# Routed expert blocks: each answer one round later, W1 and W3 in two cast tables with a gather and a wait each

**Trace summary.** One profiled execution on the slowest core, in us unless ns is written; L12 is line 12 of the kernel. 1 busy time (PEld: TensorE's weight loads), 2 busy tenths in 40 slices (PEclk: granted clock), 3 DMA queues, 4 the chain that ended last, 5 costly groups with the idle time before them and its releaser, 6 DMA issues.

```text
span 873.5 us, 12088 instructions; the slowest of 8 cores (859.0 to 873.5 us)
## 1 busy us (share of the span) xinstructions
PE 737.3 (84%) x4046; PEld 337.3 (39%) x4046; DVE 379.3 (43%) x635; ACT 247.7 (28%) x414; POOL 267.5 (31%) x304
## 2 busy tenths in 40 slices
PE   1467899999799999899895799489889889879983
PEld 1332333334445444444452354235445434333331
DVE  5865734437655467442131132113223213235767
ACT  2567413354441421122221133123222223220000
POOL 0480000000011300043464355335556545306431
PEclk9879999999999999999998899989999999989997
DMA  9999999999989999999679988983983988777997
GB/s 262 258 153 108 110 119 108 108 109 121 144 117 168 137 140 114 108 203 239 147 254 245 196 231 250 245 174 106 254 209 97 277 200 265 180 160 256 306 307 310
DMA packets 54107, 163.64 MB, mean 187 GB/s; under 512 B 19817, under 2 KB 19945, under 8 KB 49440
## 3 DMA queue, kind: packets, MB, share of 16 engines
q0 software_dynamic: 39136, 115.45, 74.2%
q1 hardware_dynamic: 10368, 33.25, 10.7%
q10 hardware_dynamic: 4544, 14.16, 4.4%
HBM read 328.50 MB, written 66.58 MB: 452 GB/s over the span
## 4 chain that ended last, share of the span: by engine, by line
PE 57%; DMA 22%; DVE 9%; issue 7%; ACT 3%; POOL 2%; DVEq 0%; SPq 0%; ACTq 0%; POOLq 0%
DMA fmA<-w,hbuf 9%; PE psH L542 7%; PE psA L542 6%; PE psB L542 6%; DMA warena<-w,hbuf 6%; DMA fmA<-y_dr,hbuf 5%; PE psG L542 5%; PE psC L554 4%; PE psD L555 4%; PE psD L542 3%; PE psE L561 3%; PE psF L692 2%; DMA biasf<-biases 2%; PE psH L693 2%; PE psC L732 2%
## 5 line engine op out<-in xcount | busy, mean ns | idle before, releaser
L410 POOL DMA_DIRECT2D warena<-sw x2 | 1.1, 548 | 221.8 <-PE psE L561 221.8
L1481 DVE TENSOR_TENSOR hbuf<-psH,scr 128x512 bf16<-128x512 f32 x23 | 15.9, 692 | 113.8 <-PE psH L542 59.2
L554 PE MATMUL psC<-fmA,hbuf 128*128 128x512 bf16 x124 | 47.9, 386 | 13.8 <-DMA fmA<-w,hbuf 10.2
L1481 DVE TENSOR_TENSOR hbuf<-psB,scr 128x512 bf16<-128x512 f32 x24 | 16.6, 692 | 95.5 <-PE psB L542 72.4
L429 POOL DMA_INDIRECT stage<-ln_dr,hbuf x24 | 24.1, 1006 | 106.3 <-DVE hbuf L1446 57.5
L1046 ACT COPY hbuf<-psE 128x1024 bf16<-128x1024 bf16 x47 | 47.9, 1019 | 26.3 <-PE psE L561 9.3
L1067 ACT ACTIVATE scr<-psG 128x512 f32<-128x512 f32 x23 | 13.7, 597 | 140.8 <-PE psG L542 102.6
L502 POOL DMA_INDIRECT fmA<-y_dr,hbuf x32 | 34.3, 1070 | 58.1 <-DMA y_dr<-pPT 24.1
L555 PE MATMUL psD<-fmA,hbuf 128*128 128x512 bf16 x124 | 48.0, 387 | 0.0
L561 PE MATMUL psE<-idbf,stage 128*128 128x128 bf16 x304 | 26.4, 237 | 20.7 <-DVE stage L1132 20.7
L1067 ACT ACTIVATE scr<-psA 128x512 f32<-128x512 f32 x24 | 14.3, 597 | 102.0 <-PE psA L542 83.8
(11 more groups left out here) (386 smaller groups left out, 1741.1 us busy)
## 6 DMA issues: line engine op xcount, KB each, us to landing
w_bf<-w13a POOLq DMA_DIRECT2D x64, 448.0 KB, 77.8
y_dr<-hbuf SPq DMA_DIRECT2D x16, 512.0 KB
y_dr<-pPT SPq DMA_DIRECT2D x16, 512.0 KB
out<-xres ACTq DMA_DIRECT2D x16, 512.0 KB
y_dr<-scr SPq DMA_DIRECT2D x15, 512.0 KB
warena<-sw POOLq DMA_DIRECT2D x3, 2048.0 KB, 17.4
xres<-x_in SPq DMA_DIRECT2D x4, 1024.0 KB, 24.9
xres<-x_in ACTq DMA_DIRECT2D x3, 1024.0 KB, 19.1
```

Of the source, the lines that this page charges most:

```text
L554: e.matmul(pc, l, rc[i], start=opens, stop=closes)
L1481: e.tensor_tensor(hrow, hidden_bank(s, 1)[:, :], bsil, ALU.mult).then_inc(*dve.tick("hm", s))
```

**Starting point.**

| what | value |
|---|---|
| time, median of 3 runs | 869.27 us (868.13 to 870.61) |
| the profiled execution's own time | 875.08 us |
| its span, slowest core (core 1) | 873.5 us |
| spans of the eight cores | 859.0 to 873.5 us |
| granted TensorE clock, mean by core | 0.945 to 0.952 |
| TensorE busy | 737.3 us, 84% of the span |
| GpSimd busy | 267.5 us, 31% |
| chain that ended last | PE 57%, DMA 22%, DVE 9%, issue 7% |

**Computes.**

```python
x = x + attention(layernorm(x))            # causal, distance-weighted, one head of 64 features
xf = layernorm(x)                          # 2048 tokens x 1024 per core
biased = xf @ gate_w.T + expert_bias       # 16 experts
topk_idx = top_k(biased, 2)                # gatew: the two sigmoid scores, normalised
for e in range(16):
    h = silu(xf @ w1[e].T + b1[e]) * (xf @ w3[e].T + b3[e])      # 1024 -> 512
    y = y + gatew[:, e:e+1] * (h @ w2[e].T + b2[e])              # 512 -> 1024
hs = silu(xf @ sw1.T + sb1) * (xf @ sw3.T + sb3)                 # shared expert, width 1024
x = x + y + hs @ sw2.T + sb2
```

**Modification.** The order of a round changes on TensorE: tokens of block s+1 transposed, W1 product, W3 product, answer of block s-2, then the transposes of block s-1's hidden rows. ScalarE and VectorE follow this order, and the loop has one round more at its end. The bf16 table is split in two, W1 (4096 columns) and the cast part of W3 (3072 columns); the W1 gather is issued after the W1 product of the lane's block and has its own semaphore, the W3 gathers follow the W3 product, and TensorE waits for W3 only ahead of the W3 product. The W2 gather of block s+1 follows the answer of block s-2. GpSimd issues five gathers per block. The fills of the gate rows on VectorE come ahead of the last blocks' products.

```diff
@@ -118,7 +118,8 @@
     out = nc.dram_tensor("out", [N, D], F32, kind="ExternalOutput").ap()
     W = {k: nc.dram_tensor(k, shp, F32, kind="ExternalInput").ap() for k, shp in WEIGHT_SHAPES.items()}
 
-    w13_bf = nc.dram_tensor("w13_bf", [NE * 128, AHEAD], BF16, kind="Internal").ap()
+    w1_bf = nc.dram_tensor("w1_bf", [NE * 128, 4096], BF16, kind="Internal").ap()
+    w3_bf = nc.dram_tensor("w3_bf", [NE * 128, AHEAD - 4096], BF16, kind="Internal").ap()
     ln2_dr = nc.dram_tensor("ln2_dr", [N, D], BF16, kind="Internal").ap()
     y_dr = nc.dram_tensor("y_dr", [NSLOT, D], F32, kind="Internal").ap()
 
@@ -400,9 +401,12 @@
             return ap.rearrange("p (a b) -> p a b", b=2048)
 
         def cast_ahead(x):
-            for c0 in range(0, AHEAD, AHEAD // AHEAD_DMAS):
-                c1 = c0 + AHEAD // AHEAD_DMAS
-                e.dma_start(out=w13_bf[x * 128:(x + 1) * 128, c0:c1], in_=W["w13a"][x * 128:(x + 1) * 128, c0:c1]
+            rows = slice(x * 128, (x + 1) * 128)
+            for c0 in range(0, 4096, 2048):
+                e.dma_start(out=w1_bf[rows, c0:c0 + 2048], in_=W["w13a"][rows, c0:c0 + 2048]
+                            ).then_inc(landed("ahead"), 16)
+            for c0 in range(0, AHEAD - 4096, 1536):
+                e.dma_start(out=w3_bf[rows, c0:c0 + 1536], in_=W["w13a"][rows, 4096 + c0:5632 + c0]
                             ).then_inc(landed("ahead"), 16)
 
         def cast_shared(half):
@@ -430,14 +434,20 @@
                                  in_offset=bass.IndirectOffsetOnAxis(ap=gidx[:, b:b + 1], axis=0),
                                  bounds_check=lim, oob_is_err=False).then_inc(landed(f"xg{s % NX}"), 16)
 
-        def gather_hidden(s):
+        def gather_w1(s):
             b, lane = block_of(s), s % LANES
-            e.indirect_dma_start(out=W13[lane][:, 0:AHEAD], out_offset=None, in_=w13_bf,
+            e.indirect_dma_start(out=W13[lane][:, 0:4096], out_offset=None, in_=w1_bf,
                                  in_offset=bass.IndirectOffsetOnAxis(ap=widx[:, b:b + 1], axis=0),
-                                 bounds_check=lim, oob_is_err=False).then_inc(landed(f"w13_{lane}"), 16)
+                                 bounds_check=lim, oob_is_err=False).then_inc(landed(f"w1_{lane}"), 16)
+
+        def gather_w3(s):
+            b, lane = block_of(s), s % LANES
+            e.indirect_dma_start(out=W13[lane][:, 4096:AHEAD], out_offset=None, in_=w3_bf,
+                                 in_offset=bass.IndirectOffsetOnAxis(ap=widx[:, b:b + 1], axis=0),
+                                 bounds_check=lim, oob_is_err=False).then_inc(landed(f"w3_{lane}"), 16)
             e.indirect_dma_start(out=W13[lane][:, AHEAD:8192], out_offset=None, in_=W["w13b"],
                                  in_offset=bass.IndirectOffsetOnAxis(ap=widx[:, b:b + 1], axis=0),
-                                 bounds_check=lim, oob_is_err=False).then_inc(landed(f"w13_{lane}"), 16)
+                                 bounds_check=lim, oob_is_err=False).then_inc(landed(f"w3_{lane}"), 16)
 
         def gather_output(s):
             b, lane = block_of(s), s % LANES
@@ -456,7 +466,8 @@
         e.wait_ge(*dve.of("widx"))
         e.wait_ge(landed("ahead"), 16 * AHEAD_DMAS * NE)
         e.wait_ge(*pe.of("sh3", 0, 3, 3))
-        gather_hidden(0)
+        gather_w1(0)
+        gather_w3(0)
         gather_output(0)
         e.wait_ge(*dve.of("b13", 1))
         e.memset(xg[2], 0.0).then_inc(*pool.tick("xz", 2))
@@ -465,11 +476,13 @@
         gather_x(2)
         gather_x(3)
         e.wait_ge(*pe.of("sh3", 1, 1, 3))
-        gather_hidden(1)
+        gather_w1(1)
+        gather_w3(1)
         e.wait_ge(*pe.of("sh3", 1, 2, 3))
         gather_output(1)
         e.wait_ge(*pe.of("sh3", 1, 3, 3))
-        gather_hidden(2)
+        gather_w1(2)
+        gather_w3(2)
         gather_output(2)
         e.wait_ge(*pe.of("btr", 0))
         gather_x(4)
@@ -478,11 +491,14 @@
                 e.wait_ge(*pe.of("btr", s + 1))
                 gather_x(s + 5)
             if s + LANES < NBLK:
+                e.wait_ge(*pe.of("bh", s, 0))
+                gather_w1(s + LANES)
+            if s + LANES < NBLK:
                 e.wait_ge(*pe.of("bh", s, 1))
-                gather_hidden(s + LANES)
-            if 1 <= s and s - 1 + LANES < NBLK:
-                e.wait_ge(*pe.of("by", s - 1))
-                gather_output(s - 1 + LANES)
+                gather_w3(s + LANES)
+            if 2 <= s and s - 2 + LANES < NBLK:
+                e.wait_ge(*pe.of("by", s - 2))
+                gather_output(s - 2 + LANES)
             if s == NBLK - 3:
                 e.wait_ge(*pe.of("bh", s, 1))
                 e.dma_start(out=pieces(SW2), in_=pieces(W["sw2"])).then_inc(landed("sw2"), 16)
@@ -806,10 +822,12 @@
         def block_hidden(s, w):
             w13, bank = W13[s % LANES], hidden_bank(s, w)
             if w == 0:
-                e.wait_ge(landed(f"w13_{s % LANES}"), 32 * (s // LANES + 1))
+                e.wait_ge(landed(f"w1_{s % LANES}"), 16 * (s // LANES + 1))
                 e.wait_ge(*act.of("xtev", s))
                 if s >= 2:
                     e.wait_ge(*dve.of("hm", s - 2))
+            else:
+                e.wait_ge(landed(f"w3_{s % LANES}"), 32 * (s // LANES + 1))
             b = block_of(s)
             group(bank[:, :], [(hot3[0:NBIAS_ROWS, b:b + 1].broadcast_to([NBIAS_ROWS, 128]),
                                 b13[0:NBIAS_ROWS, w * 512:(w + 1) * 512])], final=False)
@@ -844,23 +862,20 @@
         block_transpose(0)
         e.wait_ge(*dve.of("shm", 31))
         e.wait_ge(*dve.of("b13", 1))
-        for s in range(NBLK + 1):
+        for s in range(NBLK + 2):
+            if s + 1 < NBLK:
+                block_transpose(s + 1)
+            elif s < NBLK + 1:
+                turn_gates(0 if s < NBLK else 2)
             if s < NBLK:
                 block_hidden(s, 0)
-            if s >= 1:
-                hidden_transpose(s - 1)
-            if s < NBLK:
-                if s + 1 < NBLK:
-                    block_transpose(s + 1)
-                else:
-                    turn_gates(0)
                 block_hidden(s, 1)
-            else:
-                turn_gates(2)
             if s == NBLK - 1:
                 turn_gates(1)
-            if s >= 1:
-                block_out(s - 1)
+            if s >= 2:
+                block_out(s - 2)
+            if 1 <= s <= NBLK:
+                hidden_transpose(s - 1)
         turn_gates(3)
 
         e.wait_ge(landed("sw2"), 16)
@@ -1060,20 +1075,20 @@
 
         xt_evict(0)
         e.wait_ge(*dve.of("b13", 1))
-        for s in range(NBLK):
-            e.wait_ge(*pe.of("bh", s, 0))
-            if s >= 1:
-                e.wait_ge(*dve.of("hm", s - 1))
-            e.activation(bsil, hidden_bank(s, 0)[:, :], AF.Silu).then_inc(*act.tick("bsi", s))
-            if s >= 1:
-                ht_evict(s - 1)
+        for s in range(NBLK + 1):
             if s + 1 < NBLK:
                 xt_evict(s + 1)
             else:
-                gates_evict(0)
-        gates_evict(1)
-        ht_evict(NBLK - 1)
-        gates_evict(2)
+                gates_evict(0 if s < NBLK else 2)
+            if s < NBLK:
+                e.wait_ge(*pe.of("bh", s, 0))
+                if s >= 1:
+                    e.wait_ge(*dve.of("hm", s - 1))
+                e.activation(bsil, hidden_bank(s, 0)[:, :], AF.Silu).then_inc(*act.tick("bsi", s))
+            if s == NBLK - 1:
+                gates_evict(1)
+            if s >= 1:
+                ht_evict(s - 1)
         gates_evict(3)
         for g in range(NTT):
             e.wait_ge(*dve.of("yadd2", g))
@@ -1472,19 +1487,19 @@
             e.tensor_copy(ybuf[s % NY][:, 0:512], pc[:, :]).then_inc(*dve.tick("yev0", s))
             e.tensor_copy(ybuf[s % NY][:, 512:1024], pd[:, :]).then_inc(*dve.tick("yev", s))
 
-        for s in range(NBLK + 1):
+        for s in range(NBLK + 2):
+            if s == NBLK - 1:
+                e.memset(gateT[0][0:32, :], 1.0).then_inc(*dve.tick("gone0"))
+                e.wait_ge(*pe.of("btr", NBLK - 1))
+                e.memset(gateT[1][0:32, :], 1.0).then_inc(*dve.tick("gone"))
+            if s >= 2:
+                evict_y(s - 2)
             if s < NBLK:
                 e.wait_ge(*act.of("bsi", s))
                 e.wait_ge(*pe.of("bh", s, 1))
                 if s >= 1:
                     e.wait_ge(*pe.of("htr", s - 1))
                 e.tensor_tensor(hrow, hidden_bank(s, 1)[:, :], bsil, ALU.mult).then_inc(*dve.tick("hm", s))
-            if s == NBLK - 1:
-                e.memset(gateT[0][0:32, :], 1.0).then_inc(*dve.tick("gone0"))
-                e.wait_ge(*pe.of("btr", NBLK - 1))
-                e.memset(gateT[1][0:32, :], 1.0).then_inc(*dve.tick("gone"))
-            if s >= 1:
-                evict_y(s - 1)
 
         def shared_out(ts):
             pc, pd = ybanks(ts)
```

**Forecast.** TensorE and the DMA queue were taken to bound the routed blocks in turn. Burst stalls -12, loop end -2 and GpSimd +2 us summed to -12 us, from 869 to 857 us, between 847 and 869 in 8 cases of 10.

**After the run.** New time over old: 1.0082, so slower.

| what | before | after |
|---|---|---|
| median of 22 runs each, us | 871.48 | 880.73 |
| ratio after / before, 95% interval | | 1.0082 (1.0055 to 1.0109) |
| the profiled execution's own time, us | 875.08 | 881.08 |
| its span, slowest core, us | 873.5 (core 1) | 879.5 (core 7) |
| GpSimd busy, us | 267.5 | 311.7 |

A forecast was written before the change was run, and what follows sets the result against it.

The forecast's parts named there:

- A round without a stall: Routed blocks with weights there: TensorE practically full, 6.29 us per round, 47 rounds about 296 us; reordering gains nothing.
- Weights earlier by 3 us in each burst: W1 and W3 get 3 us more slack per burst; some five bursts gain 2 to 3 us each, about 12 us.
- a full DMA queue passes part of the gain on to W2: In the bursts, stalls shrink but don't vanish, since part of the gain passes to W2's wait; no separate size.
- The gate rows, filled earlier: At the loop's end, TensorE's 4.16 us wait for the gate rows goes, as VectorE fills them earlier.
- the extra round: At the loop's end, one more round gives back some 2 us, leaving a net gain of 2 us there.
- it has no room left, but hardly sets the pace; 2 us lost: GpSimd's five gathers take 6.3 us against a 6.29 us round; 2 us counted lost.
- The counter-case of the prediction: GpSimd falls behind, 47 rounds lose 14 us, time about 873 us; chance of slower by over 0.3%: 0.13.

The follow-up runs named there:

- two different five-gather kernels: Changed kernel with core c computing sequence (c + 4) % 8, slowest core 882.2 us; kernel before with two tables, five gathers, old order, 1.0308 times the kernel before.

**Why the prediction was wrong.**

**The main cause.** The fifth gather that GpSimd issues for every block makes one of the chip's two dies react late. On its four cores (those of the late die) ScalarE, VectorE and TensorE go on late though their input is there (late starts); ScalarE's copy of the hidden rows began 1 to 9 us late in 19 to 30 of some 46 rounds, and ScalarE's idle time before a copy that should follow at once between 440 and 740 us is 40 to 52 us, where the late die of the kernel before had 9 to 23 us. The slowest core sits on that die, so it sets the kernel's time. Shown by runs: with the new order alone, four gathers per block, the kernel took 0.988 times the kernel before (0.984 to 0.992); with a fifth gather of 8 KB added to that, which nothing reads, 1.009 times (1.004 to 1.013) with 36 to 49 us of such idle time; with all rows of it skipped, 1.013 times. The two tables and five gathers in the old order took 1.031 times. The first and the last of these ran on one chip and the small gathers on another, each against the kernel before on its own chip. In one execution with four selects per block on GpSimd up to block 21 and the 8 KB gather from block 22 on, the idle time on the late die was 4.2 us between 440 and 560 us and 19.9 us between 600 and 740 us, where kernels with five gathers throughout had 13 to 17 us in the first of these stretches. On the other, quiet die the fifth gather cost nothing that shows: with the 8 KB gather added the slowest core there took 0.7% less than in the kernel before, and with the new order alone 0.8% less.

**A round without a stall is 6.29 us of full TensorE, and reordering gains nothing in it.** Right: 6.29 us after as well.

**Weights earlier by 3 us in each burst, 12 us in all.** Right in kind; that the size fits on the quiet die is in part luck. The slowest core there went from 873.5 to 859.3 us in the profiled executions, 853.7 us in the median, close to the 857 us forecast for the whole kernel; on another chip it had 860.7 us against 874.6 us of the kernel before. But these are different cores, core 1 before and core 0 after. Core by core the quiet die gained 3, 31, 24 and 28 us. TensorE's waits for W1 and W3 (430 to 800 us) fell from 36.1 to 5.1 us on core 0 and from 23.3 to 10.8 us on core 1, and those for W2 rose from 0.7 to 36.4 us and from 11.5 to 19.2 us. So the forecast that a full DMA queue passes part of the gain on to W2 was too mild: on core 0 it passed on all of it. On the other three all weight waits together fell by 5, 8 and 16 us, less than these cores gained; the granted clock between 440 and 740 us rose as well, from 0.94 to 0.95 on this die to 0.96 to 0.97, and this die had been the one with late starts in the profile before, so not all of the gain need come from earlier weights.

**The gate rows, filled earlier.** Right: TensorE's wait for them at the end of the loop went from 4.16 to 0.46 us. What the extra round costs, forecast as 2 us, wasn't measured.

**GpSimd: "it has no room left, but hardly sets the pace; 2 us lost".** This is the step that failed. The price per gather was read rightly, 0.99 + 0.27 us, and GpSimd's own pace was indeed not the harm: it issues no weight late enough to matter on the late die (its slowest core waits 10.7 us for W2, but 13.5 us for VectorE's product of the hidden rows). What the sum left out is what gathers do to the other engines. Its size is 18 to 23 us instead of 2: the slowest core of the late die took 876.5 us in the changed kernel and that of the quiet die 853.7 us, and the 8 KB gather took the kernel with the new order from 0.988 to 1.009 times the kernel before. The first of these figures also holds what the sequences of the two dies differ in. The counter-case of the prediction, GpSimd falling behind and 14 us lost, had the right part of the kernel and a time on the right side, 873 us, by another mechanism; a GpSimd kept at least as busy with selects in place of the gather left the kernel at 866.8 and 873.3 us beside 874.0 us of the kernel before on the same chip.

**What the profile before could have said.** The late starts were in it. Between 440 and 740 us cores 0 to 3 had 8.8 to 22.6 us of idle time before ScalarE's copy of the token transposes, cores 4 to 7 0.2 to 0.7 us, and 3.4 and 4.7 us of it on cores 0 and 3 had "remote" as their releaser, another core or an unknown queue. Four gathers per round already brought some on one die; a fifth was priced as time of GpSimd alone.

**What was ruled out, and what stays open.** Not a GpSimd busy without pause: four selects per block made it at least as busy as five gathers do (65 to 71% of the time against 61 to 71%), and ScalarE's idle time stayed at 6.9 to 17.0 us. Not the number of transfers or small packets: the same 8 KB by SyncE made 6336 more small packets than none, on the same core, and left it at 10.0 to 21.7 us; but that ran on a chip where no kernel with five gathers did. Not the bytes, nor the split: the 8 KB gather is enough. Not the sequences: on one chip cores 0 to 3 were late with either half of the sequences, if in two different five-gather kernels; the unrotated changed kernel wasn't run there. Not the granted clock: in the profile of the changed kernel it was 0.955 on both dies. What on the die delays the engines isn't shown. TensorE's slow issue within a group, eight products in 4.8 us instead of 1.89 us, suggests that instruction supply or signals are held up and not one consumer, but no run shows either. That it is the rate of gathers, 0.51 to 0.54 per us and core with four a block and 0.59 to 0.68 with five (440 to 740 us), and not their number per block, is argued from these counts and wasn't tried.

The Trainium skill, page "DMA: Bandwidth & Descriptors", section "Latency and other measured facts", puts about 1 us of the GpSimd path's latency down to the emission of descriptors by its cores. The traces fit this, with 0.99 to 1.00 us of GpSimd's time per gather whether it moves 8 KB, 2 MB or nothing. The same page, section "SWDGE vs HWDGE vs iDMA", says that a DMA from GpSimd has its descriptors written by software and one from SyncE or ScalarE by dedicated logic. The two runs with a small fifth transfer fit that the difference lies in this path: 36.3 to 49.3 us of late starts from GpSimd, 10.0 to 21.7 us from SyncE, on the late die of each; they ran on different chips.

**What to carry to other kernels.**

Count a gather issued by GpSimd as more than GpSimd's own microsecond: when all cores of a die issue one every 1.5 to 1.7 us on average, as here with five per block, other engines of that die may start late, and a gather whose rows are all skipped costs the same. Before splitting one gather into two for finer waits, look at each core of the profile before: if an engine with little work starts late with "remote" or "issue" as its releaser on one die and not on the other, as here with four per block, a further gather may cost more than its microsecond. Here the reordering that needed no further gather kept its 1.2%.

**What the runs showed of the hardware that was not expected.**

- The two dies of a chip differ, and which one is late differs between chips: die 0 on two of the four chips of the experiments, die 1 on the other two, and the same one in every kernel that was profiled on a chip (three, three, two and one). On the quiet die ScalarE's idle time was at most 1.4 us in every kernel, five gathers or four.
- A skipped gather leaves packets. The added gather of 128 rows raised the core's packets by 1409 over 44 blocks, 32 per gather, in bounds and skipped alike (55516 against 54107).
- While a core's engines start late, its own DMA engines can be nearly idle: on core 7 of the changed kernel they were busy 23% and 9% of the time in two stretches of 5 us (from 605 and from 700 us), GpSimd's queue 1.1% and 5.1%, and ScalarE and VectorE stood idle with their input ready in both.
